# An eight-core time-mix and MLP kernel: block increments issued between the first and second MLP pair, residual additions by accumulating DMA, and the last gate bias added by VectorE

## The chip, the cores and the metric

The kernel runs on the 8 cores of one Trainium2 chip, each core on its own share of the batch, with no traffic between cores. The metric is the device time of the slowest core, in microseconds (us).

## The reference, cut to what matters

```python
xn = layernorm(x)                                  # x: 16 x 512 x 256, f32
out = x + attn(xn) + ffn(xn)

# attn (RWKV-6 time mix)
xx = shifted(xn) - xn
m  = tanh((xn + xx * time_maa_x) @ w1) @ w2        # five mixes: w, k, v, r, g
xw, xk, xv, xr, xg = xn + xx * (time_maa + m)
r, k, v = xr @ W_r, xk @ W_k, xv @ W_v
g = silu(xg @ W_g)
w = time_decay + tanh(xw @ decay_w1) @ decay_w2
y_t = r_t (S + u k_t v_t);  S = S * exp(-exp(w_t)) + k_t v_t     # 16 heads of 16
attn = (groupnorm(y) * ln_gamma + ln_beta) * g @ W_o

# ffn
h = layernorm(xn) * gamma + beta
z = silu(h @ dequant(fc1) + fc1_bias) @ dequant(fc2) + fc2_bias
ffn = xn + 0.5 * z
```

So what is added to the two matrix products at the end is x + xn + 0.5 * fc2_bias, in tokens by channels.

## The kernel before

A core has two sequences of 512 tokens. Each is cut into two halves of 256 tokens, which makes four units, 0 to 3 (`UNITS`). The scan over time is done in blocks of 8 tokens: `levels` on VectorE builds the products of decays inside blocks, `scores` and `inside_first`/`inside_last` give the part inside a block, `rises` on TensorE gives each block's increment of the state (the "rises": keys by token times values by token, 128 matmuls of 32x32 weights into four PSUM banks), `odd_rises` on ScalarE and `even_rises` on VectorE pick them into `start`, `scan` runs over the blocks, and `times_r` with `sum_y` multiplies the states by r in four groups. The MLP of a unit is four pairs of fc1 tiles (`mlp_in` on TensorE for fc0, fc2, fc4, fc6, then `mlp_silu` on ScalarE), and its second product is taken in `output`, with the time mix's product with W_o.

Each engine has an order written out by hand; nothing is planned at run time. There are three loops of stages: stage s (1 and 2 are the middle stages, 3 is the last) runs the scan and the first MLP product of unit s, the projections of unit n = s + 1, and the group norm and output of unit q = s - 1. Within a stage TensorE takes keys and values by token, the mixes of n, fc0, fc2, the group variance of q (`group_var`, tile "var"), the rises of s, fc4, fc6, then v, decay rank, and the rest. In the last stage the rises already stand between fc0 and fc2, and are not moved by the change.

PSUM: all tiles but y go round a ring of 7 banks in the order that `tiles()` writes down. `bank_free` makes TensorE wait until the tile seven places before has been drained, by ScalarE (`act_drained`) or by VectorE (`dve_drained`); `rises` waits for all its four banks before its first matmul.

The residual: `residual` on ScalarE (line 1006) writes x + xn of a unit into `resid`; `residual` on VectorE (L1177) adds half of fc2_bias, and for unit 0 also `early_sb` (L1184), the MLP product of unit 0 that was taken early (`early_mlp`); `add_out` (L1191) then adds the output tiles out0 and out1 as they come, and SyncE stores the unit. GpSimd (POOL) has, in the stages, only `add_xn` (L441): an accumulating DMA for each mix that adds xnT to `mixed`, four in a row and then the one of g, and project g on TensorE waits for that last one.

The end: for unit 3, `final_start` (L664, L709) takes the MLP product and the product of W_o with `gate_bias` = ln_beta * g for each half; `gate_last` (L1355) and `norm_last` (L1363) on VectorE make the gated, normalised y; `mix_products` (L672) adds its product with W_o; `final_out` (L1387) adds that to `resid`.

Of the kernel before, what the change touches and what calls it, by code (L numbers as in the profile page):

```python
# [16 lines left out]
P = 128  # L17
# [44 lines left out]
def tiles():  # L62

    def of(u, *names):
        return [(name, u) for name in names]

    last = UNITS - 1
    order = of(0, "xn", "w1", *MIXES, "v") + of(1, "xn") + of(0, "td", "mg", "dw", "k", "r")
    order += of(1, "w1") + of(0, "g") + of(1, *MIXES) + of(2, "xn") + of(0, *SCORES, "kt", "vt", "z")
    order += of(1, "v", "td") + of(0, *RISES) + of(1, "k", "mg", "dw", "r")  # L70
    order += of(0, FCS[0]) + of(1, "g") + of(0, *FCS[1:3]) + of(2, "w1") + of(0, FCS[3]) + of(1, "z") + of(0, EARLY[0]) + of(1, *SCORES)
    for s in range(1, last):
        n, q = s + 1, s - 1
        order += of(s, "kt", "vt") + of(n, *MIXES) + of(s, *FCS[:2]) + of(q, "var") + of(s, *RISES, FCS[2])
        if n < last:
            order += of(n + 1, "xn")
        order += of(s, FCS[3])
        if q == 0:
            order += of(q, EARLY[1])
        order += of(n, "v", "td", "k") + of(q, "rstd") + of(n, "mg", "dw", "r") + of(q, *OUTS) + of(n, "g", "z")  # L80
        if n < last:
            order += of(n + 1, "w1")
        order += of(n, *SCORES)
    s, q = last, last - 1
    order += of(s, "kt", "vt", FCS[0]) + of(q, "var") + of(s, *RISES, *FCS[1:]) + of(q, "rstd")
    return order + of(q, *OUTS) + of(s, "var", "rstd")
# [16 lines left out]


def after(name, u):

    return AT[name, u] + 1


def time_mix_and_mlp(nc, x, vectors, time_maa_w1, time_maa_w2, decay_w1, decay_w2, w_proj, w_o,  # L110
                     fc1_q, fc1_s, fc2_q, fc2_s, fc2_b, out):
    ctx = ExitStack()
    with ctx:
# [18 lines left out]
        fc2_sb = sb("fc2_sb", [P, FT, C])  # L132
        b2_sb = sb("b2_sb", [P, C])

# [135 lines left out]
        resid_part = sem("resid_part")  # L270
        resid_ready = sem("resid_ready")
        b2_added = sem("b2_added")
        final_filled = sem("final_filled")
        final_added = sem("final_added")
        out_stored = [sem(f"out_stored{a}") for a in range(2)]
# [66 lines left out]
        def _(sp):  # L342
# [39 lines left out]
            with nc.allow_non_contiguous_dma(reason="weights, once"):  # L382
                sp.wait_ge(tile_filled, after("w1", 0))
                sp.dma_start(fc2_sb[:].bitcast(I32), rows(fc2_q)).then_inc(fc2_loaded, 16)
                sp.dma_start(wo_sb[:], rows(w_o)).then_inc(tail_loaded, 16)
                sp.dma_start(sc2[:], spread(fc2_s.rearrange("a n -> (a n)"))).then_inc(fc2_loaded, 16)
                sp.dma_start(b2_sb[:], spread(fc2_b)).then_inc(tail_loaded, 16)
            for u in range(UNITS - 2):
# [8 lines left out]
        def _(pool):  # L397
# [41 lines left out]
            def add_xn(n, f):  # L439
                pool.wait_ge(mix_scaled, n * COUNT + order(f))  # L440
                nc.gpsimd.dma_start(mixed[f][:, :, :], xnT[:, :, tok(n, 1)], accum_op=ALU.add).then_inc(mix_added[f], 16)  # L441

            layer_norms(0)
            layer_norms(1)
# [15 lines left out]
            for n in range(2, UNITS):  # L460
                for f in MIX_ORDER:
                    add_xn(n, f)

        @block.tensor
        def _(pe):
# [235 lines left out]
            def final_start(t):  # L701

                u = UNITS - 1
                bank_free(pe, len(AT) + t)
                drained(pe, FCS[-1], u)
                pe.wait_ge(gates_ready, 1)
                mlp_products(final_ps[t][:, 0:C], u, t)
                for c in range(CT):
                    nc.tensor.matmul(final_ps[t][:, 0:C], gate_bias[:, c, t * P:(t + 1) * P], wo_sb[:, c],  # L709
                                     start=False, stop=False)  # L710

# [47 lines left out]
            for s in range(1, UNITS - 1):  # L759
# [5 lines left out]
                mixes(n)  # L765
                mlp_in(s, 0)
                mlp_in(s, 2)
                group_var(q)
                rises(s)
                mlp_in(s, 4)  # L770
# [49 lines left out]
        def _(act):  # L820
# [233 lines left out]
            normalise(3)  # L1054
            act.wait_ge(tail_loaded, 32)
            activation(wo_sb[:, :, :], wo_sb[:, :, :], ACT.Copy, scale=2.0)
            activation(b2_sb[:], b2_sb[:], ACT.Copy, scale=0.5).then_inc(tail_ready, 1)
            z(1)
            early_mlp(0)
            for s in range(1, UNITS - 1):  # L1060
# [7 lines left out]
                mlp_silu(s, 0)  # L1068
                mlp_silu(s, 2)
                odd_rises(s)  # L1070
                grows(s)
                mlp_silu(s, 4)
                if n + 1 < UNITS:
                    xn(n + 1)
                mlp_silu(s, 6)
                if q == 0:
                    early_mlp(1)
                values(n)
                deviation(q)
# [7 lines left out]
                second_norm(n)  # L1087
                residual(q)
                gates(n)
# [22 lines left out]
        def _(dve):  # L1112
# [58 lines left out]

            def residual(u):
                dve.wait_ge(resid_part, u + 1)
                if u == 0:
                    dve.wait_ge(tail_ready, 1)
                r = resid[u % 2][:, :, :]
                b2_in = tt(r, r, b2_sb[:, :].unsqueeze(1).to_broadcast([P, TT, C]), ALU.add)  # L1177
                if u > 0:
                    b2_in.then_inc(resid_ready, 1)
                else:  # L1180
                    b2_in.then_inc(b2_added, 1)
                    dve.wait_ge(b2_added, 1)
                    drained(dve, EARLY[-1], 0)
                    tt(r, r, early_sb[:, :, :], ALU.add).then_inc(resid_ready, 1)  # L1184

            def add_out(q):
                dve.wait_ge(resid_ready, q + 1)
                for t in range(TT):
                    dve.wait_ge(tile_filled, after(OUTS[t], q))
                    r = resid[q % 2][:, t]  # L1190
                    nc.vector.scalar_tensor_tensor(r, bank(OUTS[t], q)[:, 0:C], 0.5, r, ALU.mult, ALU.add  # L1191
                                                   ).then_inc(dve_drained, 1)
# [164 lines left out]
            def norm_last(u, t):  # L1357

                dve.wait_ge(gated, 1)
                dve.wait_ge(tile_filled, after("rstd", u))  # L1360
                at = slice(t * P, (t + 1) * P)
                y = y_sb[u % 2][:, :, at]
                tt(y, y, bank("rstd", u)[:, at].unsqueeze(1).to_broadcast([P, CT, P]), ALU.mult).then_inc(yg_ready, 1)  # L1363

# [17 lines left out]
            def final_out(t):  # L1382
                u = UNITS - 1
                dve.wait_ge(resid_ready, u + 1)
                dve.wait_ge(final_filled, t + 1)  # L1385
# [63 lines left out]
            for s in range(1, UNITS - 1):  # L1449
# [5 lines left out]
                for f in MIX_ORDER[:-1]:  # L1455
                    scale_mix(n, f)
                inverse(q)
                even_rises(s)
                scan(s)
# [10 lines left out]
                y_out(s)  # L1470
                residual(q)
                add_out(q)
# [15 lines left out]
            y_out(u, slice(CT // 2, CT))  # L1488
            residual(q)
            residual(u)  # L1490
            gate_last(u)
# [52 lines left out]
```

## Time and profile before

| | us |
|---|---|
| median of 3 runs | 188.66 (187.73 to 188.71) |
| the profiled execution's own time | 188.43 |
| its span on the slowest core (core 3) | 186.7 |
| spans of the eight cores | 184.5 to 186.7 |
| cores with a mean granted TensorE clock of 0.991 / of 1.000 | 5 / 3 |
| busy on core 3: PE / DVE / ACT / POOL | 166.4 / 153.1 / 114.5 / 34.2 |

PE is TensorE's matmuls, PEld its weight loads, DVE VectorE, ACT ScalarE. All times below are from the span's start on the core named. A timeline row gives its start, its length from the first to the last of the instructions merged in it, and in brackets the engine's idle time ahead of it with what ended it.

### The profile page before, as it was taken

What the parts mean: (1) busy time and instruction counts of PE and PEld (TensorE: products, weight loads), DVE (VectorE), ACT (ScalarE), POOL (GpSimd) and SP (SyncE); (2) the same over time, 40 slices, a digit from 0 to 9 for tenths busy, and PEclk for the clock granted to TensorE, in tenths of its full rate; (3) what the DMA queues carried; (4) which work ended last, traced back from release to release, by engine and by line L of the source; (5) the groups of instructions that cost most, each with busy time, mean ns of one, the idle gap of its engine ahead of it and who ended that gap; (6) DMA issues with size and microseconds to landing.
All of it is one profiled execution on the core that took longest, in us unless ns stands there. A gap on an engine that the chain in (4) does not pass through costs nothing. (4 is left out here: it accounts for less than half of the span.)

```text
span 186.7 us, 4046 instructions; the slowest of 8 cores (184.5 to 186.7 us)
## 1 busy us (share of the span) xinstructions
PE 166.4 (89%) x1610; PEld 126.7 (68%) x1610; DVE 153.1 (82%) x261; ACT 114.5 (61%) x231; POOL 34.2 (18%) x67
## 2 busy tenths in 40 slices
PE   7769896979898878899999689969999999999984
PEld 6536683657867447798657469936778789575972
DVE  2398999999999999799869999899992499994512
ACT  3319689989976438671986579886800879801000
POOL 2639693230000000720020004500200000000000
PEclk9999999999999999979999999999999999999999
DMA  4899991070000000490003011930301000000101
GB/s 109 214 279 298 287 332 21 4 116 4 0 0 0 4 0 0 61 164 7 0 10 52 2 56 18 160 54 0 56 0 42 18 4 4 0 0 0 61 0 56
DMA packets 9523, 11.62 MB, mean 62 GB/s; under 512 B 960, under 2 KB 8992, under 8 KB 9248
## 3 DMA queue, kind: packets, MB, share of 16 engines
q1 hardware_dynamic: 6240, 8.21, 15.1%
q0 software_dynamic: 3264, 3.15, 11.7%
q8 instruction: 13, 0.21, 0.5%
q14 instruction: 6, 0.05, 0.1%
HBM read 7.16 MB, written 1.05 MB: 44 GB/s over the span
## 5 line engine op out<-in xcount | busy, mean ns | idle before, releaser
L1331 DVE TENSOR_TENSOR z_buf<-start,rk 128x2048 f32<-128x2048 f32 x16 | 35.9, 2286 | 0.6 <-PE y_ps L635 0.5
L441 POOL DMA_DIRECT2D mixed<-xnT x12 | 14.9, 1765 | 88.4 <-DVE mixed L1208 88.4
L664 PE MATMUL ring<-fc_sb,y 128*128 128x256 f32 x128 | 29.5, 383 | 0.6 <-ACT y L992 0.6
L664 PEld LDWEIGHTS ring<-fc_sb,y 128*128 128x128 f32 x128 | 23.7, 190 | 5.3 <-issue 1.2
L635 PE MATMUL y_ps<-z_buf,gather 128*32 128x256 f32 x256 | 17.1, 385 | 3.8 <-DVE z_buf L1331 3.8
L471 PE MATMUL ring<-hT_hi,fc_hi 128*128 128x256 f32 x64 | 19.8, 310 | 0.0
L471 PE MATMUL ring<-hT_hi,fc_lo 128*128 128x256 f32 x64 | 18.6, 290 | 0.0
L471 PE MATMUL ring<-hT_lo,fc_hi 128*128 128x256 f32 x64 | 18.5, 290 | 0.0
L877 ACT ACTIVATE mixed<-ring,vec 128x256 f32<-128x256 f32 x40 | 15.7, 497 | 3.1 <-PE ring L511 1.9
L992 ACT ACTIVATE y<-ring,vec 128x256 f32<-128x256 f32 x32 | 13.2, 502 | 4.4 <-PE ring L471 4.4
L1208 DVE TENSOR_TENSOR mixed<-mixed,xx 128x512 f32<-128x512 f32 x20 | 13.2, 687 | 2.4 <-ACT mixed L877 2.4
L635 PEld LDWEIGHTS y_ps<-z_buf,gather 128*32 128x32 f32 x256 | 6.7, 109 | 12.1 <-DVE z_buf L1331 5.6
L471 PEld LDWEIGHTS ring<-hT_hi,fc_hi 128*128 128x128 f32 x64 | 12.6, 197 | 2.2 <-issue 1.7
L471 PEld LDWEIGHTS ring<-hT_lo,fc_hi 128*128 128x128 f32 x64 | 12.7, 198 | 0.1
L471 PEld LDWEIGHTS ring<-hT_hi,fc_lo 128*128 128x128 f32 x64 | 12.6, 196 | 0.0
L566 PE MATMUL ring<-e,head_ones 128*64 128x256 f32 (+2 forms) x64 | 9.2, 416 | 3.2 <-DVE resid L1191 1.7
L1312 DVE SCALAR_TENSOR_TENSOR start<-ring,parity,start 128x128 f32<-128x128 f32 x32 | 8.5, 340 | 2.2 <-ACT start L949 2.2
L933 ACT ACTIVATE vx<-ring,here 128x512 f32<-128x512 f32 x16 | 9.8, 711 | 0.9 <-PE ring L590 0.9
L715 PE MATMUL y_ps<-early_sb 128*128 128x256 f32 x26 | 8.9, 507 | 1.2 <-DVE early_sb L1390 1.2
L1321 DVE TENSOR_TENSOR_SCAN start<-grow,start 128x1056 f32<-128x1056 f32 x4 | 9.4, 2357 | 0.4
L956 ACT ACTIVATE g_sb<-ring 128x512 f32<-128x512 f32 x4 | 2.4, 598 | 10.9 <-PE ring L471 10.9
L672 PE MATMUL ring<-wo_sb,y_sb 128*128 128x256 f32 x32 | 8.5, 392 | 0.6 <-DVE y_sb L1363 0.6
(151 smaller groups left out, 360.0 us busy)
## 6 DMA issues: line engine op xcount, KB each, us to landing
mixed<-xnT POOLq DMA_DIRECT2D x12, 256.0 KB, 5.3
y<-fc_q SPq DMA_DIRECT2D x1, 1024.0 KB, 11.2
y<-fc_s SPq DMA_DIRECT2D x1, 1024.0 KB, 14.1
fc_sb<-fc_q SPq DMA_DIRECT2D x1, 1024.0 KB, 13.1
sc<-fc_s SPq DMA_DIRECT2D x1, 1024.0 KB, 12.7
out<-resid SPq DMA_DIRECT2D x3, 256.0 KB, 2.2
x_sb<-x SPq DMA_DIRECT2D x2, 256.0 KB, 4.0
x_sb<-x SPq DMA_DIRECT2D x1, 512.0 KB, 9.2
```

The source lines that it names most:

```text
L441: nc.gpsimd.dma_start(mixed[f][:, :, :], xnT[:, :, tok(n, 1)], accum_op=ALU.add).then_inc(mix_added[f], 16)
L471: last = nc.tensor.matmul(ring[0:rows, AT[name, u] % RING, part], w, m, start=start, stop=stop)
L566: last = nc.tensor.matmul(ring[rows, AT[name, n] % RING, at:at + width], head_ones[:], e[:, a], start=True, stop=True)
L635: last = nc.tensor.matmul(y_ps[rows, g // 2], gather[:, k], z[:, i * 2 + lo, a], start=(k == 0), stop=(k == STRIPES - 1))
L664: last = nc.tensor.matmul(out, y1[q % 2][:, f, t * P:(t + 1) * P], fc2_sb[:, f], start=(f == 0), stop=(alone and f == FT - 1))
L715: nc.tensor.matmul(out, idle[:, 0:P], idle[:, :], start=True, stop=True)
L877: last = activation(mixed[f][:, a], pair(TILE_OF[f], n)[:, a], ACT.Identity, bias=vec[:, k:k + 1])
L933: last = activation(vx[:, i].rearrange("p t c -> p (t c)"), bank("vt", u), ACT.Copy, scale=here[:, i:i + 1])
L992: last = activation(y1[u % 2][:, f + k], pair(f"fc{f}", u)[:, k], ACT.Silu, bias=vec[:, FC1B + f + k:FC1B + f + k + 1])
L1208: tt(m, m, xx[n % 2][:, :, :], ALU.mult).then_inc(mix_scaled, 1)
L1321: nc.vector.tensor_tensor_scan(s, grow[:, :, :].rearrange("p l i -> p (l i)"), s, 0.0, ALU.mult, ALU.add).then_inc(scan_done, 1)
L1331: tt(z_of(u, g)[:, :, :, :], start[:, g * lanes:(g + 1) * lanes, 0:BLOCKS].unsqueeze(3).to_broadcast([P, lanes, BLOCKS, STEP]), rk[u % 2][ ...
```

## The change

Five things change. (1) In the middle stages TensorE takes the rises straight after fc0, ahead of fc2 and of the variance of q; ScalarE moves `odd_rises` and `grows` ahead of the second `mlp_silu`, and VectorE takes `even_rises` ahead of `inverse(q)`. The order of tiles in the ring follows. (2) Half of fc2_bias and the early product are added to `resid` by accumulating DMAs from GpSimd's queue in place of VectorE; `b2_sb` is held for both token tiles, by two loads and one wider scaling on ScalarE. (3) ScalarE's `residual(q)` in the middle stages moves from ahead of `gates` to ahead of `values`. (4) In GpSimd's queue `add_residual(n - 2)` stands ahead of the g mix's addition; for unit 0 it waits for its first DMA before it issues the second. (5) TensorE no longer multiplies `gate_bias` by W_o; `norm_last` adds `gate_bias` to y.

```diff
@@ tiles
-        order += of(s, "kt", "vt") + of(n, *MIXES) + of(s, *FCS[:2]) + of(q, "var") + of(s, *RISES, FCS[2])
+        order += of(s, "kt", "vt") + of(n, *MIXES) + of(s, FCS[0], *RISES, FCS[1]) + of(q, "var") + of(s, FCS[2])
@@
+def residual_adds(u):
+
+    return u // 2 + (1 if u % 2 else 2)
@@
-        b2_sb = sb("b2_sb", [P, C])
+        b2_sb = sb("b2_sb", [P, TT, C])
@@ sync
-                sp.dma_start(b2_sb[:], spread(fc2_b)).then_inc(tail_loaded, 16)
+                for t in range(TT):
+                    sp.dma_start(b2_sb[:, t], spread(fc2_b)).then_inc(tail_loaded, 16)
@@ gpsimd
+            def add_residual(u):
+
+                pool.wait_ge(resid_part, u + 1)
+                if u == 0:
+                    pool.wait_ge(tail_ready, 1)
+                r = resid[u % 2][:, :, :]
+                nc.gpsimd.dma_start(r, b2_sb[:, :, :], accum_op=ALU.add
+                                    ).then_inc(resid_added[u % 2], 16)
+                if u == 0:
+                    pool.wait_ge(resid_added[0], 16)
+                    drained(pool, EARLY[-1], 0)
+                    nc.gpsimd.dma_start(r, early_sb[:, :, :], accum_op=ALU.add).then_inc(resid_added[u % 2], 16)
@@
             for n in range(2, UNITS):
-                for f in MIX_ORDER:
+                for f in MIX_ORDER[:-1]:
                     add_xn(n, f)
+                add_residual(n - 2)
+                add_xn(n, G_)
+            for u in range(UNITS - 2, UNITS):
+                add_residual(u)
@@ tensor, final_start
-                pe.wait_ge(gates_ready, 1)
                 mlp_products(final_ps[t][:, 0:C], u, t)
-                for c in range(CT):
-                    nc.tensor.matmul(final_ps[t][:, 0:C], gate_bias[:, c, t * P:(t + 1) * P], wo_sb[:, c],
-                                     start=False, stop=False)
@@ tensor, middle stages
                 mlp_in(s, 0)
+                rises(s)
                 mlp_in(s, 2)
                 group_var(q)
-                rises(s)
                 mlp_in(s, 4)
@@ scalar
-            act.wait_ge(tail_loaded, 32)
+            act.wait_ge(tail_loaded, 48)
...
-            activation(b2_sb[:], b2_sb[:], ACT.Copy, scale=0.5).then_inc(tail_ready, 1)
+            activation(b2_sb[:, :, :], b2_sb[:, :, :], ACT.Copy, scale=0.5).then_inc(tail_ready, 1)
@@ scalar, middle stages
                 mlp_silu(s, 0)
-                mlp_silu(s, 2)
                 odd_rises(s)
                 grows(s)
+                mlp_silu(s, 2)
                 mlp_silu(s, 4)
...
                     early_mlp(1)
+                residual(q)
                 values(n)
...
                 second_norm(n)
-                residual(q)
                 gates(n)
@@ vector
-            def residual(u):
...
             def add_out(q):
-                dve.wait_ge(resid_ready, q + 1)
+                dve.wait_ge(resid_added[q % 2], residual_adds(q) * 16)
@@ vector, norm_last
-                tt(y, y, bank("rstd", u)[:, at].unsqueeze(1).to_broadcast([P, CT, P]), ALU.mult).then_inc(yg_ready, 1)
+                tt(y, y, bank("rstd", u)[:, at].unsqueeze(1).to_broadcast([P, CT, P]), ALU.mult).then_inc(scaled_last, 1)
+                dve.wait_ge(scaled_last, t + 1)
+                tt(y, y, gate_bias[:, :, at], ALU.add).then_inc(yg_ready, 1)
@@ vector, final_out
-                dve.wait_ge(resid_ready, u + 1)
+                dve.wait_ge(resid_added[u % 2], residual_adds(u) * 16)
@@ vector, middle stages
+                even_rises(s)
                 inverse(q)
-                even_rises(s)
                 scan(s)
...
                 y_out(s)
-                residual(q)
                 add_out(q)
@@ vector, last stage
-            residual(q)
-            residual(u)
             gate_last(u)
```

## Rows read from the trace of the kernel before

**Rows 1.** Cores: span in us and mean granted TensorE clock

```profile
core 3: 186.7 us, clock 0.991
...
core 6: 185.2 us, clock 1.000
```

**Rows 2.** Windows, core 3, PE alone: length, busy (instructions), clock, DMA share, GB/s

```profile
78.00:80.00 2.00, 2.00 (x53) 0.64 1.08 156
80.00:82.00 2.00, 2.00 (x12) 0.50 1.12 160
```

**Rows 3.** Chain of work that ended last, core 3: start us, us, what

```profile
162.75 1.07 PE y_ps L635 x16
...
181.92 2.01 PE ring L672 x8
```

**Rows 4.** Timeline of PE, stage 1: a pause, 24 fc0/fc2 matmuls, variance, rises

```profile
66.36 1.07 PE L635 MATMUL y_ps<-z_buf,gather 128*32 128x256 f32 x16 [1.78 <-DVE z_buf L1331]
...
72.02 0.36 PE L471 MATMUL ring<-hT_hi,fc_hi 128*128 128x256 f32 x1
...
74.84 0.28 PE L471 MATMUL ring<-hT_hi,fc_lo 128*128 128x256 f32 x1
75.72 1.04 PE L648 MATMUL ring<-head_mean,y_sq 128*128 128x16 f32 x8 [0.60 <-ACT y_sq L963]
76.68 1.90 PE L607 MATMUL ring<-vx,kt_sb 32*32 32x128 f32 x128
```

**Rows 5.** Timeline of ACT, stage 1: the mixes, and v

```profile
72.02 3.04 ACT L877 ACTIVATE mixed<-ring,vec 128x256 f32<-128x256 f32 x8 [0.64 <-PE ring L511]
...
88.84 0.60 ACT L900 ACTIVATE v_sb<-ring 128x512 f32<-128x512 f32 x1 [1.34 <-PE ring L471]
```

**Rows 6.** Timeline of DVE, stage 1

```profile
79.03 2.16 DVE L1312 SCALAR_TENSOR_TENSOR start<-ring,parity,start 128x128 f32<-128x128 f32 x8 [1.27 <-ACT start L949]
...
94.96 0.69 DVE L1208 TENSOR_TENSOR mixed<-mixed,xx 128x512 f32<-128x512 f32 x1 [1.77 <-ACT mixed L877]
```

**Rows 7.** Timeline of DVE, end of stage 1 and stage 2

```profile
104.53 0.68 DVE L1340 TENSOR_TENSOR y_sb<-y_sb,y_ps 128x512 f32<-128x512 f32 x1
...
107.79 0.69 DVE L1155 TENSOR_TENSOR hT_lo<-hT,hT_hi 128x512 fp32r<-128x512 f32 x1 [0.46 <-ACT hT_hi L863]
...
117.48 2.16 DVE L1312 SCALAR_TENSOR_TENSOR start<-ring,parity,start 128x128 f32<-128x128 f32 x8 [0.96 <-ACT start L949]
```

**Rows 8.** Timeline of PE, end of stage 1 and stage 2

```profile
107.06 1.08 PE L566 MATMUL ring<-e,head_ones 128*64 128x512 f32 x4 [1.69 <-DVE resid L1191]
...
111.30 0.36 PE L471 MATMUL ring<-hT_hi,fc_hi 128*128 128x256 f32 x1
...
124.46 1.07 PE L635 MATMUL y_ps<-z_buf,gather 128*32 128x256 f32 x16 [1.61 <-DVE z_buf L1331]
```

**Rows 9.** Timeline of ACT, stage 2: v

```profile
121.87 0.60 ACT L900 ACTIVATE v_sb<-ring 128x512 f32<-128x512 f32 x1 [0.88 <-PE ring L471]
```

**Rows 10.** Timeline of DVE, stage 3

```profile
153.10 0.18 DVE L1344 TENSOR_SCALAR var_eps<-ring 128x32 f32<-128x32 f32 x1
153.38 0.35 DVE L1347 RECIPROCAL var_inv<-var_eps 128x32 f32<-128x32 f32 x1
153.66 2.06 DVE L1312 SCALAR_TENSOR_TENSOR start<-ring,parity,start 128x128 f32<-128x128 f32 x8
```

**Rows 11.** Timeline of POOL: the g mix's accumulating DMA in stage 1

```profile
95.95 1.20 POOL L441 DMA_DIRECT2D mixed<-xnT  x1 [15.28 <-DVE mixed L1208]
```

**Rows 12.** Landing of accumulating DMAs (L441): the one at 96, then all twelve

```profile
DMA to landing us min/median/max: 3.8/3.8/3.8
...
DMA to landing us min/median/max: 3.8/5.3/7.3
```

**Rows 13.** Timeline of PE, the end: the first of two groups

```profile
174.88 1.03 PE L709 MATMUL ring<-wo_sb,mixed 128*128 128x256 f32 x4
```

**Rows 14.** Timeline of DVE, the end

```profile
181.44 0.75 DVE L1363 TENSOR_TENSOR y_sb<-y_sb,ring 128x256 f32<-128x256 f32 x2 [4.05 <-PE ring L657]
```

More of the change, by code:

```diff
@@ L270, in time_mix_and_mlp @@
         resid_part = sem("resid_part")
-        resid_ready = sem("resid_ready")
-        b2_added = sem("b2_added")
+        resid_added = [sem(f"resid_added{a}") for a in range(2)]
         final_filled = sem("final_filled")
+        scaled_last = sem("scaled_last")
         final_added = sem("final_added")
@@ L1170, in scale_fc2 @@
                 nc.vector.scalar_tensor_tensor(fc2, fc2.bitcast(I32), -128.0, sc2[:], ALU.add, ALU.mult).then_inc(fc2_ready, 1)
-            def residual(u):
[L1173 to L1184, printed above, removed]
             def add_out(q):
-                dve.wait_ge(resid_ready, q + 1)
+                dve.wait_ge(resid_added[q % 2], residual_adds(q) * 16)
                 for t in range(TT):
```

## The prediction

> **What bounds the kernel now.** I read the cores first. The slowest, core 3, spans 186.7 us at a mean clock of 0.991; core 6 spans 185.2 at 1.000 [rows 1]. The windows of core 3 say where it loses: the granted clock is 0.64 between 78 and 80 us and 0.50 between 80 and 82, so TensorE falls from 2.4 to 1.2 GHz for a while in stage 1 [rows 2]. That is 2 x 0.36 + 2 x 0.50 = 1.7 us of TensorE's work; the spans differ by 1.5.
>
> Then the chain that ended last. From 162.75 us on it is TensorE without a break worth naming, to the last eight matmuls at 181.92 [rows 3]. The timelines give what lies ahead. In stage 3 VectorE leads up to 162.75. From stage 2's first y sum (124.46, where TensorE waited 1.61 for VectorE [rows 8]) to the start of stage 3 TensorE works without waits. Before 124.46 VectorE sets the pace from 107.79 on, and that start waits for ScalarE's hT, which stands behind VectorE's y of unit 1 at 104.53 [rows 7]. VectorE was late there because it waited until 94.96 for ScalarE's g mix [rows 6], and ScalarE was late for want of TensorE's v, taken at 88.84 after a wait of 1.34 [rows 5]. So the path is TensorE in stage 1, VectorE from 95 to 124, TensorE to stage 3, VectorE to 162.75, TensorE to the end. In each stretch only a gain of its leader counts.
>
> **The rises, stage 1.** TensorE starts the 24 matmuls of fc0 and fc2 from 72.02 to 74.84, 0.12 apart, so a pair takes 1.44 and the next could start at 74.96. It waits for the squares until 75.72 (0.60 by the row, 0.76 from start to start), takes the variance in 0.96 and the rises in some 1.85, to 78.5 [rows 4]. In the new order fc0 ends at 73.45. The rises need the ring bank of mix w drained, half of ScalarE's 3.04 us from 72.02, so 73.6 [rows 5]: a new wait of 0.2. They run to 75.5, fc2 to 76.9, the variance to 77.9, its squares long there, and fc4 starts 0.6 earlier. Bounds: 0.4 (0.60 less 0.2) and 0.76 (no new wait). v, ScalarE's work behind it and VectorE's scaling at 94.96 move with it [rows 5, 6].
>
> VectorE gains more at first. It is free at 77.76 and waits 1.27 for the odd rises [rows 6]. In the new order ScalarE has its mixes done at 75.1 [rows 5] and comes to the odd rises one silu later, so they are there when VectorE has scaled its mixes, at 77.2; `inverse` then comes behind the even rises, and the scan is 1.3 earlier. But the scaling of g waits for ScalarE, so past 95 only 0.6 is kept.
>
> **The rises, stage 2.** `split_z` at 107.79 waits for ScalarE (0.46 idle), so it moves by 0.6 and no more; from there to the even rises VectorE is continuous but for 0.96 ahead of them [rows 7]. TensorE starts fc0 at 111.30 [rows 8], now 110.7; the rises follow at 112.1 and end at 114.0, and ScalarE's odd ones follow within a us or so, before VectorE comes, at 115.3 or 115.4: the idle goes. `inverse` costs the same 0.56 behind as ahead (153.10 to 153.66 in stage 3 [rows 10]), and its variance is done by 116.4 (fc2 1.44, variance 0.96), when VectorE is still at the even rises. The y sum at 124.46 moves by 0.6 + 1.0 = **1.6**. TensorE has 11.55 us of work from 111.30 to 122.85, where its wait of 1.61 began [rows 8]; 0.6 earlier that is 122.2, still ahead of 122.9. Bounds: 0.96 (nothing inherited) and 0.6 + 1.61 = 2.2 (all of TensorE's wait gone). I take 1.6, the sum of the rows' own idles. TensorE's run to stage 3 and VectorE's to 162.75 inherit it.
>
> **Residual work taken from VectorE.** Stage 1: two operations between y of unit 1 and `add_out`, 1.4 us by their starts. TensorE waited 1.69 for `add_out`, to 107.06 [rows 8], and gets its bank some 2 us earlier. kt, vt and ScalarE's vx come earlier too, which keeps ScalarE ahead of VectorE in stage 2. But VectorE waits for hT all the same [rows 7], and no gain beyond the 1.6 follows. The others, one in stage 2 and two at the end, stand ahead of waits for TensorE (4.05 the last [rows 14]). Worth 0; with the cover gone, up to 0.7 each.
>
> **ScalarE's residual, moved.** It takes 1.08 us, now ahead of v. ScalarE waits 1.34 for v in stage 1 and 0.88 in stage 2 [rows 5, 9]: hidden, then 0.2 short, and ScalarE has further waits before what it feeds is due. Cost 0; with no cover, 1.08 a stage. The wider bias copy, and the second load on SyncE's queue, fall in the first 60 us, where VectorE leads: 0.
>
> **GpSimd's queue.** In stage 1 ScalarE is free for the residual at 87.5 - 0.6 = 86.9 and done at 88.0 [rows 5]. A lone accumulating DMA lands 3.8 us after its issue [rows 11, 12]: bias at 91.8, early product at 95.6; g's addition is scaled, and issued, at 95.1, as before less 0.6 [rows 6]. `add_out` asks at 103.9 [rows 7]. Now let each take L. GpSimd waits L, issues for 1.2 [rows 11], and g's addition, behind it, lands at 89.2 + 2L. Project g may start at 101.5 at the latest (103.9, less 1.8 for the product and 0.6 for ScalarE's gate) before ScalarE's squares are late. L below 6.1 costs nothing; above, 2 us for each us. Rows for L: 3.8 alone, 7.3 the worst of all twelve, in a batch [rows 12]. These two are issued alone, nearest to 3.8. Cost 0, upper bound 2 x (7.3 - 6.1) = 2.4. In the other stages one DMA has 10 us.
>
> The DMA at 95.95 was issued while VectorE ran two-input operations in SBUF, and it landed in 3.8 all the same [rows 11, 12]. A rule speaks against this change: the Trainium skill, SBUF — State Buffer, "SBUF: two separate sides", has VectorE and GpSimd take a shared port pair in turn, one blocked while the other's instruction holds it, and a GpSimd DMA's descriptors can't be written meanwhile. By it a landing could be late by one of VectorE's 2.3 us z multiplications, L = 6.1, which still leaves the sum where it is.
>
> **The end.** TensorE drops eight matmuls in two groups of four, each 1.03 long by the row and 0.86 from start to next start: 1.7 off the path [rows 13]. VectorE's multiplications take 0.42 each (0.75 for both [rows 14]), and a dependent operation starts 0.10 after its forerunner ends (153.28 to 153.38 [rows 10]). The added addition makes the first half 0.53 later. The second half is ready 4 x 0.42 + 3 x 0.10 = 2.0 after 181.44's counterpart; TensorE comes to it 0.48 + 0.53 + 0.86 = 1.9 after (181.92 less 181.44, the delay, four matmuls [rows 3, 14]): at most 0.1. Net 1.7 - 0.5 = **1.2**. Bounds: 0.65 (both additions delay TensorE) and 1.7.
>
> **The clock.** Ahead of the fall core 3 had 0.6 of waiting, the variance (16 columns a matmul) and the rises, in a row [rows 4]. In stage 2 variance and rises stood together without the wait, and the clock held. The change puts fc2 between them and drops the wait, so I expect it to hold in stage 1 too: the slowest core is then one like core 6, 1.5 less [rows 1]. Against it, TensorE now idles about 2 us in one piece ahead of stage 2's mixes, since it gets kt and vt done early; a pause of 1.78 at 64 us brought no fall [rows 4]. Ends: 0 and 1.7 gained.
>
> **Sum.** 188.43 (the profiled execution, its span of 186.7 and 1.7 around it) - 1.6 - 1.2 - 1.5 = 184.1. The median of the runs is 0.23 above that execution; I say 184.2.
>
> **Rivals.** *The clock still falls* on a late core, in stage 1 or behind the new pause: 188.66 - 2.8 = 185.8. For it: five of eight cores fell, the slowest counts, and the margin is unknown; against it, stage 2. *The early gain is lost*: ScalarE or the ring's banks hold the rises, or the clock falls in two stages; what is left is the end's 1.2, 187.4, or with half of that no change. *Slower*: the two chained DMAs of stage 1. At L = 8.7 g's addition comes 5.2 late, 184.2 + 5.2 = 189.4, so from about there on the change costs; the rows have 3.8 to 7.3. *The diff has no effect*, as where the ring's order held the rises back to their old place: the tile order moves with it, so little speaks for that.
>
> **Chances.** Forecast 0.50, clock falls 0.30, early gain lost 0.12 (0.07 faster, 0.05 no change), chained DMAs 0.05, no effect 0.03. A measurement of this kernel tells about 0.5%, 0.94 us. Faster 0.50 + 0.30 + 0.07 = 0.87; same 0.08; slower 0.05. The range holds the two likeliest, from 183.3 (stage 2's 2.2 and part of the end's 1.7) to 186.4 (the clock falls, and the end gives 0.65).
>
> **What would show it.** Right: no idle ahead of L1312 in stages 1 and 2; stage 2's first y sum some 1.6 earlier on a core without a fall; L709's matmuls gone and the end 1.2 nearer to the last y sum; clock 1.000 on the late cores; the early product landed by 96. Wrong: a clock under 1 on the slowest core, an idle of TensorE ahead of project g or of the decay products, VectorE waiting for `resid`.

## The result, and the profile after

The kernel after takes 185.47 us (median, 185.31 to 185.57), the kernel before, run beside it, 188.19 (187.67 to 188.71): a ratio of 0.986 with a 95% interval of 0.9827 to 0.9892. Ratios, and what is counted over executions, leave disturbed executions out. The time is inside the range given, but 1.3 above the forecast of 184.2 and next to the rival "the clock still falls", 185.8. The profiled execution took 185.41, its slowest core 183.6. The cores after, span and mean granted clock:

```profile
core 0: 183.6 us, clock 0.981
...
core 3: 182.6 us, clock 0.991
...
core 5: 181.9 us, clock 1.000
```

Before, an undisturbed core spanned 185.2 and the slowest 186.7 at 0.991 [rows 1]. The slowest is now at 0.981: its clock falls twice. In each of the four executions of the kernel after, a core at 0.981 has the longest span, in one of them level with a core at 0.991. Core 0's windows (PE alone: length, busy with instructions, clock, DMA share, GB/s) show one fall at the start and one in stage 2:

```profile
8.00:10.00 2.00, 1.95 (x7) 0.50 0.99 304
...
110.00:112.00 2.00, 2.00 (x12) 0.50 0.00 0
112.00:114.00 2.00, 2.00 (x103) 0.65 0.03 8
```

No core has a window below 0.99 between 76 and 84 us any more, where five had one before [rows 2]. Instead cores 0, 1, 3, 4 and 7 have one between 106 and 114, and cores 0 and 6 one in the first 14 us. TensorE's timeline on core 0 shows what stands ahead of the fall:

```profile
104.02 1.08 PE L589 MATMUL ring<-e,head_ones 128*64 128x512 f32 x4 [0.23 <-DVE resid L1196]
...
108.58 1.15 PE L534 MATMUL ring<-m_sb,w_sb 32*128 32x256 f32 x16 [2.00 <-DVE p L1274]
```

The wait of 1.69 for `add_out` [rows 8] is down to 0.23, kt and vt (keys and values by token) are done early, and nearly all of TensorE's idling here stands in one piece of 2.00 us ahead of stage 2's mixes. Behind it the clock halves.

**Where the time went, core by core.** A fall moves everything behind it, so I measure on cores without one, from a milestone: the first y sum behind the pause of 1.78 (row at 66.36 in [rows 4]). Before, core 6 has it at 66.49 and a span of 185.2, so 118.7 to the end, core 1 likewise (184.5 less 65.75). After, core 5 has:

```profile
66.35 1.07 PE L658 MATMUL y_ps<-z_buf,gather 128*32 128x256 f32 x16 [1.79 <-DVE z_buf L1336]
...
110.82 1.89 PE L630 MATMUL ring<-vx,kt_sb 32*32 32x128 f32 x128
...
120.98 1.07 PE L658 MATMUL y_ps<-z_buf,gather 128*32 128x256 f32 x16
...
177.17 1.99 PE L695 MATMUL ring<-wo_sb,y_sb 128*128 128x256 f32 x8 [1.04 <-DVE y_sb L1370]
```

The span less the milestone, 181.9 - 66.35, is 115.55: 3.2 less than before, where I had summed 2.8 without the clock. The rises (L630) and the y sum start without a wait. At the end TensorE waits 1.04 for the first half of y, with the bias that VectorE now adds. VectorE's timeline, same core:

```profile
105.60 0.69 DVE L1174 TENSOR_TENSOR hT_lo<-hT,hT_hi 128x512 fp32r<-128x512 f32 x1 [1.91 <-ACT hT_hi L882]
...
113.69 2.15 DVE L1317 SCALAR_TENSOR_TENSOR start<-ring,parity,start 128x128 f32<-128x128 f32 x8
115.76 0.18 DVE L1349 TENSOR_SCALAR var_eps<-ring 128x32 f32<-128x32 f32 x1
116.04 0.35 DVE L1352 RECIPROCAL var_inv<-var_eps 128x32 f32<-128x32 f32 x1
116.31 2.29 DVE L1326 TENSOR_TENSOR_SCAN start<-grow,start 128x1056 f32<-128x1056 f32 x1
118.64 8.90 DVE L1336 TENSOR_TENSOR z_buf<-start,rk 128x2048 f32<-128x2048 f32 x4
...
168.05 0.75 DVE L1345 TENSOR_TENSOR y_sb<-y_sb,y_ps 128x256 f32<-128x256 f32 x2 [2.73 <-PE y_ps L658]
...
179.27 0.42 DVE L1394 SCALAR_TENSOR_TENSOR resid<-ring,resid 128x256 f32<-128x256 f32 x1 [0.44 <-PE ring L695]
```

The same operations of core 6 before:

```profile
66.49 1.07 PE L635 MATMUL y_ps<-z_buf,gather 128*32 128x256 f32 x16 [1.78 <-DVE z_buf L1331]
...
106.37 0.69 DVE L1155 TENSOR_TENSOR hT_lo<-hT,hT_hi 128x512 fp32r<-128x512 f32 x1 [0.46 <-ACT hT_hi L863]
116.06 2.16 DVE L1312 SCALAR_TENSOR_TENSOR start<-ring,parity,start 128x128 f32<-128x128 f32 x8 [0.96 <-ACT start L949]
...
123.05 1.07 PE L635 MATMUL y_ps<-z_buf,gather 128*32 128x256 f32 x16 [1.62 <-DVE z_buf L1331]
...
170.12 0.75 DVE L1340 TENSOR_TENSOR y_sb<-y_sb,y_ps 128x256 f32<-128x256 f32 x2 [2.74 <-PE y_ps L635]
182.61 0.42 DVE L1387 SCALAR_TENSOR_TENSOR resid<-ring,resid 128x256 f32<-128x256 f32 x1 [0.44 <-PE ring L672]
```

Counted from the milestone, `split_z` (the hT_lo row) is 0.63 earlier (39.88 to 39.25), stage 2's first y sum 1.93 (56.56 to 54.63), the last stage's y_out the same 1.93 (103.63 to 101.70), and the last operation 3.20 (116.12 to 112.92), so that the end gives 1.27. Core 3 after, one of the five with a fall in stage 2, passes the milestone early:

```profile
65.90 1.07 PE L658 MATMUL y_ps<-z_buf,gather 128*32 128x256 f32 x16 [1.78 <-DVE z_buf L1336]
```

Its span of 182.6 leaves 116.7, so the fall costs it 1.15 against core 5. The five lose 1.1 to 1.25 each; core 0 loses 1.1, with 0.6 more for its start (milestone at 66.96). With core 3 before (186.7 less 66.36 is 120.3, 1.6 over an undisturbed core), the slowest core's change closes: -3.2 for the schedule, -1.6 for stage 1's fall, +1.1 for stage 2's and +0.6 for the start give -3.1, as 186.7 to 183.6.

**The new DMAs.** GpSimd's timeline, core 0, and then how long all five accumulating DMAs of `resid` took to land (the two shown 3.3 each):

```profile
87.20 0.89 POOL L455 DMA_DIRECT2D resid<-b_sb  x1 [5.93 <-ACT resid L1025]
90.81 0.86 POOL L460 DMA_DIRECT2D resid<-early_sb  x1 [2.71 <-DMA resid<-b_sb]
94.37 1.20 POOL L447 DMA_DIRECT2D mixed<-xnT  x1 [2.70 <-DVE mixed L1213]
...
DMA to landing us min/median/max: 3.3/3.3/3.9
```

The bias is issued at 87.2 (86.9 to 88.0 was forecast), both are in by 94.1, and g's addition waits for VectorE, not for the queue.

### The profile page after: what moved, and what is told of

Its sections match the earlier page's. It is cut to its first block and busy times, and to the rows that moved or that the text cites. A ratio compares the mean times of both kernels' runs of the same rounds, so it can differ in the third digit from the quotient of the medians.

```text
span 183.6 us, 4033 instructions; the slowest of 8 cores (181.9 to 183.6 us)
## 1 busy us (share of the span) xinstructions
PE 164.7 (90%) x1602; PEld 125.4 (68%) x1602; DVE 150.3 (82%) x258; ACT 114.3 (62%) x231; POOL 38.7 (21%) x72
## 5 line engine op out<-in xcount | busy, mean ns | idle before, releaser
L455 POOL DMA_DIRECT2D resid<-b_sb x4 | 3.5, 886 | 39.8 <-ACT resid L1025 39.8
```

## The experiments

All run on eight cores. Theory at this point: the schedule did what was forecast and somewhat more; what is missing is the clock, behind the joined pause. Rivals: the GpSimd queue or the DMAs cost something; the fall in stage 2 comes from the new tile order, not from the pause.

**The parts one by one.** `e1_rises` is the kernel before with the new tile order alone (and its counterparts on ScalarE and VectorE):

```diff
-        order += of(s, "kt", "vt") + of(n, *MIXES) + of(s, *FCS[:2]) + of(q, "var") + of(s, *RISES, FCS[2])
+        order += of(s, "kt", "vt") + of(n, *MIXES) + of(s, FCS[0], *RISES, FCS[1]) + of(q, "var") + of(s, FCS[2])
                 mlp_in(s, 0)
+                rises(s)
                 mlp_in(s, 2)
                 group_var(q)
-                rises(s)
```

> The kernel before with part 1 alone: rises behind fc0, odd and even rises ahead of the second silu and of inverse; residual on VectorE and the end as before. My theory (the gain in the middle is VectorE's idle ahead of the even rises, and DMA residuals add nothing to it): the idles of 1.27 and 0.96 ahead of the even rises go, stage 2's first y sum is 1.6 to 1.9 earlier on a core without a fall of the clock, the clock doesn't fall in stage 1, and the pause of TensorE ahead of stage 2's mixes stays split as before (1.7 and 0.5), so it doesn't fall in stage 2 either: 188.2 - 1.9 - 1.5 = 184.8, ratio 0.982. Rival (the fall in stage 2 comes from the new order of the tiles, not from the joined pause): cores fall near 108 to 114 us as in the changed kernel, and the time is about 185.8 to 186.3, ratio 0.988 to 0.990.

Measured: 186.07, ratio 0.9883 (0.9848 to 0.9918), 1.3 above what was expected. No core falls between 66 and 130 us. TensorE, core 0:

```profile
104.30 1.08 PE L566 MATMUL ring<-e,head_ones 128*64 128x512 f32 x4 [1.69 <-DVE resid L1191]
107.40 1.15 PE L511 MATMUL ring<-m_sb,w_sb 32*128 32x256 f32 x16 [0.54 <-DVE p L1269]
110.92 1.89 PE L607 MATMUL ring<-vx,kt_sb 32*32 32x128 f32 x128 [0.72 <-ACT mixed L877]
...
120.88 1.07 PE L635 MATMUL y_ps<-z_buf,gather 128*32 128x256 f32 x16
```

The idling is split, 1.69 and 0.54, and the clock holds. But the rises wait 0.72 for the mix bank that ScalarE drains, and VectorE waits 0.21 for the odd ones. VectorE's first z multiplication is 1.6 earlier from the milestone at 65.77, but TensorE comes last now: the y sum is at 55.11 from it, 1.45 earlier than before, not 1.93. What makes the difference is ScalarE, which empties the mix bank: first its row here, then that of core 5 in the kernel after.

```profile
109.19 3.04 ACT L877 ACTIVATE mixed<-ring,vec 128x256 f32<-128x256 f32 x8
```

```profile
109.11 3.02 ACT L896 ACTIVATE mixed<-ring,vec 128x256 f32<-128x256 f32 x8 [0.46 <-PE ring L534]
```

Here it comes straight from its work on kt and vx and begins 43.4 after the milestone; there it is ready early, waits 0.46 for TensorE, and begins at 42.8. Cores without a fall take 117.3 to 117.6 from the milestone, 1.1 to 1.4 less than before. The rest of what was missed lies at the start: cores 1, 4 and 7 fall in the first 16 us, and core 1, the slowest at 184.6, passes the milestone only at 67.31.

`e2_end` is the kernel before with the new last gate alone:

```diff
-                pe.wait_ge(gates_ready, 1)
                 mlp_products(final_ps[t][:, 0:C], u, t)
-                for c in range(CT):
-                    nc.tensor.matmul(final_ps[t][:, 0:C], gate_bias[:, c, t * P:(t + 1) * P], wo_sb[:, c],
...
-                tt(y, y, bank("rstd", u)[:, at]...to_broadcast([P, CT, P]), ALU.mult).then_inc(yg_ready, 1)
+                tt(y, y, bank("rstd", u)[:, at]...to_broadcast([P, CT, P]), ALU.mult).then_inc(scaled_last, 1)
+                dve.wait_ge(scaled_last, t + 1)
+                tt(y, y, gate_bias[:, :, at], ALU.add).then_inc(yg_ready, 1)
```

> The kernel before with part 5 alone: the products of gate_bias with W_o dropped and gate_bias added by VectorE. Theory: 1.7 less on TensorE, 0.5 more on VectorE, 1.2 in all, and the falls in stage 1 stay: 187.0, ratio 0.9936. The end, from the last y sum's end to the last final_out's start, shrinks by 1.2 to 1.3. Rival (both additions delay TensorE, or the gain is hidden by a later wait): 0.65 or less, ratio 0.9965 or more.

Measured: 186.82, ratio 0.9929 (0.9902 to 0.9956), for 187.0 expected. VectorE, core 0:

```profile
169.87 0.75 DVE L1337 TENSOR_TENSOR y_sb<-y_sb,y_ps 128x256 f32<-128x256 f32 x2 [2.74 <-PE y_ps L636]
...
181.09 0.42 DVE L1386 SCALAR_TENSOR_TENSOR resid<-ring,resid 128x256 f32<-128x256 f32 x1 [0.44 <-PE ring L673]
```

From y_out to the last operation 11.22 instead of 12.49: 1.27, the same as in the kernel after. Stage 1 is that of the kernel before, with its wait of 0.59 ahead of the variance, but only core 4 falls there in this profiled execution: the five of eight before were one draw of several.

`e3_resid` is the kernel before with the residual's parts alone: DMAs for VectorE's additions, ScalarE's residual moved, the bias in two copies.

```diff
+                residual(q)
                 values(n)
...
                 second_norm(n)
-                residual(q)
                 gates(n)
...
                 y_out(s)
-                residual(q)
                 add_out(q)
...
+                add_residual(n - 2)
+                add_xn(n, G_)
```

> The kernel before with parts 2 to 4 alone: residual additions by accumulating DMA, ScalarE's residual ahead of values, order of the rises and the end as before. Theory: nothing gained, 0 to 0.2 us, ratio 0.999 to 1.000; TensorE's pause ahead of stage 2's mixes becomes one of 2.0, and at least two cores show a fall there, beside those in stage 1 (0.60 wait, variance, rises), so it may be slower by up to 1. Rival (taking residual off VectorE is itself worth its 0.7 to 1.4 us a stage): ratio 0.990 to 0.994.

Measured: 188.87, ratio 1.0026 (1.0002 to 1.0049): no gain, if anything a loss. Its undisturbed core 2 takes 184.5 less 65.77, 118.7, as before; so the residual's parts alone change nothing in the schedule. But cores 0, 3 and 7 now fall behind the joined pause, with before's tile order. (Cores 1 and 6 still fall in stage 1.) Core 3, TensorE's timeline, a window, and VectorE's wait for the odd rises:

```profile
108.63 1.15 PE L534 MATMUL ring<-m_sb,w_sb 32*128 32x256 f32 x16 [2.00 <-DVE p L1278]
...
110.00:112.00 2.00, 2.00 (x10) 0.50 0.00 0
...
117.39 2.16 DVE L1321 SCALAR_TENSOR_TENSOR start<-ring,parity,start 128x128 f32<-128x128 f32 x8 [1.59 <-ACT start L972]
```

On core 2 that wait is 0.95. With the old order VectorE waits there anyway, so a fall in this place costs the three cores 1.5 to 1.7 from the milestone (120.2 to 120.4), and not the 1.1 to 1.25 of the kernel after.

Since the fall comes with the pause and either tile order, and stays out with the new order and a split pause, the order is not its cause.

**The pause filled.** `e4_fill` is the kernel after with four idle matmuls, 1.89 us by their row, into y's bank once VectorE has read y from it:

```diff
                 if s == 1:
                     sum_y(q, GROUPS - 1)
+                if s > 1:
+                    pe.wait_ge(y_ready, s)
+                    keep_clock_with(ident, wo_sb[:, 0], 4)
                 mixes(n)
```

> The changed kernel with four idle matmuls of 128x256 on TensorE (about 1.7 us) in the pause between values by token and the mixes of stage 2, written to y's bank, which is free there. Theory (the falls of stage 2 come from the joined pause of 2.0 us): no core falls between 106 and 114 us, the idle of 0.64 to 0.70 ahead of stage 2's even rises on such cores goes, and the time is 0.7 to 1.1 under the changed kernel's 185.5: 184.6, ratio 0.981. Rival (the falls come from the mixes, which use a quarter of the rows, or from the rises): the clock still falls, 185.5, ratio 0.986.

Measured: 184.19 (183.78 to 184.42), ratio 0.9783 (0.9749 to 0.9818), against 0.986 for the change as made. TensorE, core 4, timeline and window:

```profile
106.24 1.89 PE L739 MATMUL y_ps<-wo_sb,ident 128*128 128x256 f32 x8
108.40 1.15 PE L534 MATMUL ring<-m_sb,w_sb 32*128 32x256 f32 x16 [0.27 <-DVE p L1282]
...
110.00:112.00 2.00, 1.95 (x74) 1.00 0.00 0
```

No core falls in stages 1 to 3; the undisturbed core 5 takes 181.4 less 65.84, 115.56, as that of the kernel after, so the idle matmuls delay nothing. This is the test of the theory: 1.3 us come back, where 0.7 to 1.1 had been expected, and a fall costs 1.1 to 1.25. One core, 4, still falls at the start.

**Without the DMAs.** `e5_rises_end` is the kernel before with the tile order and the last gate, as in the first two diffs, the residual left on VectorE; of the whole change it lacks:

```diff
+                add_residual(n - 2)
...
-                residual(q)
                 add_out(q)
```

> The kernel before with parts 1 and 5, and without the residual DMAs. My theory (the residual DMAs bring only the 0.2 us by which ScalarE's odd rises are early enough, and cost more by the clock's fall in stage 2): 186.07 - 1.3 = 184.8, ratio 0.981, below the changed kernel's 185.5, and no fall of the clock between 70 and 120 us on any core. Rival (parts 2 to 4 are worth having): 185.5 or more.

Measured: 184.81 (184.63 to 185.1), ratio 0.9847 (0.9826 to 0.9867). The full change took 185.31 to 185.57, so by the medians this is 0.7 faster; the two were not run side by side, and their ratios overlap. Yet its undisturbed cores take 116.0 to 116.3 from the milestone, 0.5 to 0.8 more than those of the kernel after, and stage 2's y sum and the last operation are both 0.5 later. So the residual's parts are worth 0.5 beside the new order, and give back more in the clock.

**The stage 1 fall.** `e9_varfill` is the kernel before with one idle matmul in stage 1's wait for the squares, nothing else:

```diff
                 mlp_in(s, 2)
+                if s == 1:
+                    pe.wait_ge(y_ready, 1)
+                    nc.tensor.matmul(y_ps[:, 0], ident[:, :], wo_sb[:, 0], start=True, stop=True)
                 group_var(q)
```

> The kernel before with one idle matmul (0.43 us) in the 0.76 us that TensorE waits for the squares ahead of stage 1's variance; nothing else moved. Theory A (the fall in stage 1 needs the wait in front of variance and rises): it goes on most cores, and the time is 0.5 to 1.5 under before, 186.7 to 187.8, ratio 0.992 to 0.997. Theory B (variance and rises standing together are enough, the wait is not needed): four or more cores still fall between 76 and 84 us, ratio 1.000.

Measured: 187.43, ratio 0.9956 (0.994 to 0.9972). Core 3, timeline and window of TensorE:

```profile
75.21 0.60 PE L770 MATMUL y_ps<-wo_sb,ident 128*128 128x256 f32 x2
75.97 1.04 PE L648 MATMUL ring<-head_mean,y_sq 128*128 128x16 f32 x8 [0.16 <-ACT y_sq L966]
76.93 1.90 PE L607 MATMUL ring<-vx,kt_sb 32*32 32x128 f32 x128
...
78.00:80.00 2.00, 2.00 (x72) 1.00 1.11 163
```

No core falls between 76 and 84. By itself that would be weak, as one core in `e2_end` and two in `e3_resid` do. But over nine executions no core spans more than 185.9, where the kernel before, run beside it, had a core of 186.1 to 186.9 in 11 of 13. With the wait shortened from 0.60 to 0.16, variance and rises still stand together behind it, and the clock holds. So the fall needs the wait, and a single idle matmul undoes it; whether it needs the narrow matmuls and the rises behind the wait as well was not tested. The gain, 0.8 by the medians, is smaller than the fall's 1.6, because the slowest core is then the one with the latest start: milestones lie between 65.72 and 66.60 in the profiled execution, the latest on core 3, which has no fall.

**The start.** `e6_start` is `e4_fill` with more idle matmuls at the start, `e10_re_start` the same start on `e5_rises_end`:

```diff
-            keep_clock(y_ps[:, 0], 6)
+            keep_clock(y_ps[:, 0], 8)
...
             xn_turn(0)
-            keep_clock(y_ps[:, 0], 3)
+            keep_clock(y_ps[:, 0], 5)
```

> The changed kernel with the four idle matmuls of e4_fill ahead of stage 2's mixes, and 8 and 5 idle matmuls in place of 6 and 3 in the first 11 us. Theory (the falls that are left come from the pauses of 1.1 to 1.2 us in the first 16 us): the cores that were at 0.990 or 0.991 are fewer, the time is 0 to 0.4 under e4_fill's 184.2: 184.0, ratio 0.976. Rival (the idle matmuls run into the work that they wait beside): 184.2 to 184.8.

> e5_rises_end (rises moved, gate_bias by VectorE, no residual DMAs) with 8 and 5 idle matmuls in place of 6 and 3 in the first 11 us. Theory (e5's falls are all in the first 18 us and cost about 0.4): 184.4, ratio 0.981 to 0.983, few cores under 1.000. If it comes out level with e6_start's 184.1, the residual DMAs bring nothing even with the pause filled; if 0.2 to 0.3 above, they are worth just what ScalarE's earlier odd rises are.

Measured: `e6_start` 184.12 (183.81 to 184.59), ratio 0.9806 (0.9785 to 0.9827), no better than `e4_fill`. No core falls at the start, but in the profiled execution core 5 does in a place where none had:

```profile
66.66 1.07 PE L658 MATMUL y_ps<-z_buf,gather 128*32 128x256 f32 x16 [1.79 <-DVE z_buf L1344]
...
68.00:70.00 2.00, 2.00 (x11) 0.53 0.00 0
70.00:72.00 2.00, 2.00 (x21) 0.61 0.00 0
```

It is the pause of 1.78 that the prediction took as harmless; the fall costs 0.6 (the span less the milestone is 116.14, on core 4 115.56). `e10_re_start` has no fall on any core and takes 184.64 (ratio 0.9805, 0.9779 to 0.983), four of its six executions between 184.33 and 184.70. What stands ahead of an early fall can be read from all thirteen profiled kernels: of 104 cores, 11 fell between 6 and 12 us, and on these TensorE had waited 1.95 to 2.65 us ahead of its first transposes of xn; on the others that wait was at most 1.91. Seven more cores fell between 12 and 16 us behind shorter waits, and none of the 24 with more idle matmuls did either.

`e11_best` adds to `e6_start` three idle matmuls in that pause, in the bank that kt takes next:

```diff
             scores(1)
+            pe.wait_ge(tail_ready, 1)
+            bank_free(pe, AT["kt", 1])
+            for _ in range(3):
+                nc.tensor.matmul(bank("kt", 1)[:, 0:C], ident[:, :], wo_sb[:, 0], start=True, stop=True)
             sum_y(0, 2)
```

> e6_start with three more idle matmuls (1.3 us) in the pause of 1.8 us ahead of the third y sum of unit 0, where one core of e6_start fell. Theory: no core falls in 66 to 72 us, all at 0.998 or more in most runs: 183.8, ratio 0.978. Rival (they delay the y sum or the keys by token): 184.2 or more.

Measured: 183.76, ratio 0.9792 (0.974 to 0.9845), five of six executions between 183.66 and 183.85. Core 4:

```profile
64.11 1.56 PE L785 MATMUL ring<-wo_sb,ident 128*128 128x256 f32 x6
65.95 1.07 PE L658 MATMUL y_ps<-z_buf,gather 128*32 128x256 f32 x16 [0.28 <-DVE z_buf L1348]
```

No fall on any core, spans 181.3 to 181.9. It is the fastest version, below both kernels, and its 183.66 (profiled) is what the arithmetic gives for the kernel after without falls: 188.43 less 3.2 less 1.6 is 183.6. Beside `e10_re_start`, on the same chip and also without a fall, it is 0.9 faster. Of that 0.5 is the schedule (115.5 to 115.7 from the milestone for 116.0 to 116.2): that is what the residual's parts are worth when the clock is kept. The other 0.4 lies ahead of the milestone, which the slowest core passes at 66.30 here and at 66.70 there; why is not shown.

**The queue.** `e7_chain` lengthens the chained DMAs of stage 1 by three that add zeros:

```diff
+                    for more in range(3):
+                        pool.wait_ge(resid_added[0], 32 + 16 * more)
+                        nc.gpsimd.dma_start(r, zeros[:, :, :], accum_op=ALU.add).then_inc(resid_added[0], 16)
```

> The changed kernel with three more accumulating DMAs of a tile of zeros for unit 0, each waited for before the next is issued. By the price in the prediction (a chain that pushes g's addition past 101.5 costs what it is late): b and early land at 90.6 and 94.1, the others at 97.7, 101.3 and 104.9, g's addition is issued at 102.4 and lands at 106.2, 4.9 us past 101.3, so the time is 185.5 + 4.9 = 190.4, plus up to 1 for a longer pause of TensorE. Rival (DMAs on this queue stay hidden, the price is nothing): 185.5.

`e8_late` is the kernel after with ScalarE's residual back in its old place:

```diff
-                residual(q)
                 values(n)
...
                 second_norm(n)
+                residual(q)
                 gates(n)
```

> The changed kernel with part 3 undone: ScalarE's residual ahead of gates again. Theory: in stage 1 the residual part is ready at 98.0 and not at 87; GpSimd issues the bias at 98.1, waits for it till 101.6, issues the early product, and g's addition behind both at 102.5, landing at 106.3; TensorE's project g waits some 7 us for it, 5 past its slack: 190.4. Stage 2's single DMA has time enough. Rival (the order on ScalarE doesn't matter): 185.5.

Measured: 194.27 (ratio 1.034, 1.031 to 1.0369) and 194.48 (1.0377, 1.0329 to 1.0424). In `e7_chain`, core 1, GpSimd, TensorE and the window say it:

```profile
101.84 0.86 POOL L465 DMA_DIRECT2D resid<-zeros  x1 [3.19 <-DMA resid<-zeros]
...
106.90 3.78 PE L499 MATMUL ring<-mixed,wg_sb 128*128 128x256 f32 x8 [7.60 <-DMA mixed<-xnT]
...
110.00:112.00 2.00, 2.00 (x8) 0.50 0.00 0
```

g's matmuls begin 7.5 later than at 99.36 in the kernel after. The prediction gave them until 101.5, so 5.4 of that is late; the medians differ by 8.8, and 194.27 is 3 to 4 above what was expected. The rest, some 3.4, I put down to the clock, by subtraction: it is 0.50 on every core from about 103 until 108 to 112, the eight matmuls take 3.78 instead of 1.89, and core 1, the slowest, falls once more between 122 and 126. In `e8_late` the bias's DMA waits for ScalarE and goes out 11 us later, at 98.34 instead of 87.20, and with the early product's behind it holds g's addition just as long (core 6):

```profile
98.34 0.89 POOL L455 DMA_DIRECT2D resid<-b_sb  x1 [17.04 <-ACT resid L1025]
...
106.98 3.78 PE L494 MATMUL ring<-mixed,wg_sb 128*128 128x256 f32 x8 [7.41 <-DMA mixed<-xnT]
```

So the slower rival's mechanism exists, 9 us of it with the clock that it costs. In the change as made its point is never reached, because ScalarE's residual was moved with the DMAs.

## Why the prediction was right, and where it failed

- **What bounds the kernel**: right. TensorE in stage 1, VectorE to stage 2's y sum, TensorE to stage 3 and at the end; what moved the y sum (1.93) arrived whole at the last stage's y_out (1.93).
- **Rises, stage 1**: right, 0.63 for 0.6.
- **Rises, stage 2**: the idle of 0.96 is gone as forecast; the term was mis-sized, 1.93 for 1.6. `inverse` does not cost the same behind the rises as ahead: from the even rises to the scan it is 2.62 now (116.31 less 113.69) and was 2.25 (118.31 less 116.06), 0.37 instead of 0.56. With 0.63 for 0.6 and 0.07 for a shorter scan (2.29 for 2.36) that makes 0.63 + 0.96 + 0.19 + 0.07 = 1.85 of the 1.93.
- **Residual work taken from VectorE: worth 0**: wrong in size. Parts alone add to 1.4 + 1.3 + 0 = 2.7 from the milestone (`e1_rises`, `e2_end`, `e3_resid`), together they give 3.2. The step that failed is "no gain beyond the 1.6 follows". The new order needs the mix bank drained earlier, and ScalarE has it drained in time only with kt and vx early (the rows under `e1_rises`): without that, 0.72 of wait for TensorE and 0.21 for VectorE. I had named the cover in stage 1 and not asked for it in stage 2.
- **ScalarE's residual moved, GpSimd's queue**: right, cost 0. Landings of 3.3 to 3.9 for L = 3.8. The bias in stage 1 landed 3.3 after its issue at 87.20, while VectorE ran the z multiplications (8.94 us from 82.67 on core 0). The Trainium skill, SBUF — State Buffer, "SBUF: two separate sides", has GpSimd kept from writing a DMA's descriptors while VectorE runs an operation in a 2-port perf mode, and an operation with two SBUF inputs hold the shared port pair only against a GpSimd operation that reads SBUF. The prediction took that rule more widely, when it let a landing be late by one of these two-input multiplications; this landing shows no such delay.
- **The end**: right, 1.27 for 1.2 (`e2_end`, 1.27 alone).
- **The clock**: half wrong, and it decided the time. Stage 1's fall went, for the reason given as far as the wait goes (`e9_varfill` has the same effect without the new order). But the step failed that set "TensorE now idles about 2 us in one piece" aside because "a pause of 1.78 at 64 us brought no fall": the pause of 2.00 came as written, and five of eight cores fell behind it, at 1.1 to 1.25 each. The prediction's own sign of being wrong, a clock under 1 on the slowest core, came with it. `e4_fill` shows the cause, `e3_resid` and `e1_rises` that it is not the tile order. The evidence was eight cores of a single execution; `e6_start` has a core that falls behind the 1.78 as well.
- **Not in the prediction at all**: falls in the first 14 us, on two cores of the profiled execution, which put core 0's milestone 0.6 later.
- **The sum**: 188.43 - 1.6 - 1.2 - 1.5 is 184.13, and with the 0.23 to the median it is 184.4, not the 184.2 given.

The outcome is therefore the rival "the clock still falls, behind the new pause", at 185.47 for 185.8. I had it at 0.30. That the time lies in the range and so near this rival is in part luck, for errors cancel: against 184.2 the schedule gave 0.4 more, the fall took 1.1 and the start 0.6. The same holds for `e4_fill`'s 184.2, with 0.4 more from the schedule and a late start on the slowest core. The fall was cheaper than its price of 1.7 because VectorE leads in that stretch once its wait for the odd rises is gone; where it still has that wait, in `e3_resid`, the fall costs 1.5 to 1.7.

What stays open: why one core falls and another with the same timeline does not, and how much of stage 1's fall the narrow matmuls and the rises take part in.

## What to carry to other kernels

When work is taken off an engine, add up where TensorE's waits will stand afterwards: two short waits that become one longer can cost the clock more than the work saved, and a few idle matmuls into a free bank give it back (here 1.3 us for four). Compare cores without a fall, counted from a common milestone, and look at the parts in pairs: a part that is worth nothing alone can be what another part needs. Work moved to a DMA queue is free only if its source is ready before the queue's next customer: one call of ScalarE left in its old place turned 0 into 9 us.

## What the runs showed of the hardware

- TensorE's granted clock: in the profiled executions the pause of 2.00 us was followed by 1.2 GHz on 5 of 8 cores (3 of 8 in `e3_resid`), the pause of 1.78 by it on 1 of 8 in `e6_start` and on none in the eleven other kernels that have it. Idling of 1.69 and 0.54 with work between (48 cores), or the pause of 2.00 with idle matmuls in it (24), was followed by it on none. The wait of 0.60 with variance and rises behind it was, on 5, 1 and 2 of 8 (before, `e2_end`, `e3_resid`). In the pauses of 7.3 to 7.8 us of `e7_chain` and `e8_late` every core was at 1.2 GHz before the pause was over, and up to 5 us beyond it. The Trainium skill, TensorE: Matmul & The Clock Gate, "Part 1: The HAM clock gate", says that the ratio of the gate follows how busy the array was recently, with two levels, and that the monitor runs free of the kernel's start. The traces agree with the levels (0.50 and 1.00, between them only windows that hold a change). That cores with the same timeline fall or not, and that in the kernel after another core was the slowest in nearly each execution, fits a monitor that runs free of the kernel; no run here shows the monitor itself.
- A fall costs what its stretch's leader loses: 1.5 to 1.7 where TensorE led or VectorE waited for it (stage 1; stage 2 of `e3_resid`), 1.1 to 1.25 where VectorE led (stage 2 after), 0.6 behind the pause of 1.78 (`e6_start`).
- The accumulating DMA of the residual issues in 0.86 to 0.89 us and lands in 3.3 to 3.9, g's in 1.20 and 3.8 [rows 11, 12]; in the chain of `e7_chain` one was issued 3.6 to 4.05 after the other.
